# Attention over blocks of 32 keys in 32x32 tiles of TensorE, instead of blocks of 64 keys

### Which function is being tuned?

```python
z = jnp.einsum('bhqd,bhkd->bhqk', qh, kh) / math.sqrt(nd)      # B=32, H=16, T=128, nd=8
z = jnp.where(jnp.tril(ones(T, T)), z, -jnp.inf)
attn = jax.nn.softmax(z, axis=-2)                              # over queries
out = jnp.einsum('bhqk,bhkd->bhqd', attn, vh)
x = x + tanh(g_xattn) * (out.reshape(B, T, D) @ Wc.T + bc)     # q from layernorm(x), k and v from ctx
h = square(relu(layernorm(x) @ W_fc.T)); y = h @ W_proj.T
x = x + tanh(g_ffn) * spikes_of_5_steps(y) / 5
```

### Which lines change?

Keys are cut into four blocks of 32 instead of two of 64. Four heads, those of one row group of q and k, stand over one another in the 128 partitions, and block t meets the queries from 32 t on (128, 96, 64 and 32 of them). Masks and scores are written by tiles of 32 rows and 32 columns, one for each of four heads and two row groups; v's projection by tiles of 128 rows and 32 columns. Counted in matmuls, a unit has 8 masks of 128 columns (2 of 256 before) and 32 score matmuls (8 before); attention times v stays at 16 matmuls per sequence, with other widths; v's projection has 64 per group of four sequences (16 before). The exponentials stay at 16 per sequence. The maxima are four reductions per unit (two before). Weighted v is one GpSimd instruction of 512 elements per partition (two of 128 before), no longer padded with zeros. The rows of the output projection's weights are put in order by eight small loads.

```diff
+KEYS = 32
+BLOCKS = T // KEYS
+WIDTHS = [T - KEYS * t for t in range(BLOCKS)]
+PROBS_AT = [GROUPS * sum(WIDTHS[:t]) for t in range(BLOCKS)]
...
-            sp.dma_start(late_sb[:], w_late).then_inc(late_loaded, 16)
+            n = 2 * ND
+            for h in range(H // 2):
+                at = (h % TILES * 2 + h // TILES) * n
+                sp.dma_start(wc[h * n:(h + 1) * n, :], w_late[at:at + n, 0:D]).then_inc(late_loaded, 16)
+            sp.dma_start(late_sb[:, D:], w_late[:, D:]).then_inc(late_loaded, 16)
...  exps(u)
-                for high in range(2):
+                for t in range(BLOCKS):
                     for b in range(UNIT):
-                        for i in range(2):
...
+                        r = p * UNIT + b
+                        c = t * GROUPS + r
+                        first = PROBS_AT[t] + r * WIDTHS[t]
+                        e = act.activation(probs[s % 2][:, first:first + WIDTHS[t]],
+                                           scores_of(p)[:, b, t * T:t * T + WIDTHS[t]], ACT.Exp,
+                                           bias=neg_max[:, s % 2, t, r:r + 1], accum_out=row_sum[:, s % 2, c:c + 1])
...  weigh_v(s)
-                for high in range(2):
-                    dst = v_pad[s % 2][:, high * PAIRS * VP:(high + 1) * PAIRS * VP]\
-                        .rearrange("p (r c) -> p r c", c=VP)[:, :, VP // 2:].rearrange("p r (a d) -> p r a d", a=2)
-                    m = pool.tensor_tensor(dst, v_all[:, s, :].rearrange("p (r a d) -> p r a d", a=2, d=ND),
-                                           inv_sum[:, high, :, :].unsqueeze(3).to_broadcast([T, PAIRS, 2, ND]), ALU.mult)
+                pool.tensor_tensor(v_pad[s % 2][:].rearrange("p r (j d) -> p r j d", d=ND),
+                                   v_all[:, s, :].rearrange("p (r d) -> p r d", d=ND).unsqueeze(2)
+                                   .to_broadcast([T, BLOCKS * GROUPS, SHARE, ND]),
+                                   inv_sum[:].unsqueeze(3).to_broadcast([T, BLOCKS * GROUPS, SHARE, ND]), ALU.mult)\
+                    .then_inc(v_pad_ready, 1)
...  project_v(g)
-                    for half in range(2):
-                        for head, rows in ((0, half), (1, 1 - half)):
-                            dst = ps[rows * HALF:(rows + 1) * HALF, i * D:(i + 1) * D]
-                            m = pe.matmul(dst.rearrange("p (r a d) -> p r a d", a=2, d=ND)[:, :, head, :],
-                                          ctx_all[:, at + half * HALF:at + (half + 1) * HALF],
-                                          wv.rearrange("k (r a d) -> k r a d", a=2, d=ND)[:, :, head, :],
+                    for t in range(BLOCKS):
+                        for j in range(SHARE):
+                            m = pe.matmul(ps[j * KEYS:(j + 1) * KEYS, i * D + t * KEYS:i * D + (t + 1) * KEYS],
+                                          ctx_all[:, at + t * KEYS:at + (t + 1) * KEYS],
+                                          wv.rearrange("k (g j d) -> k g j d", j=SHARE, d=ND)[:, :, j, :],
                                           start=True, stop=True)
...  scores(u)
-                for b in range(UNIT):
-                    diag = scores_of(p)[:, b, :].rearrange("p (j q) -> p j q", q=T)[:, :, 0:HALF]
-                    pe.matmul(diag, ident_bf[:], tri[:], start=True, stop=False, skip_group_check=True)
-                for high in range(2):
+                for j in range(SHARE):
                     for b in range(UNIT):
                         rows = slice((p * UNIT + b) * ROWS, (p * UNIT + b + 1) * ROWS)
-                        keys = k_all[rows, s * T + high * HALF:s * T + (high + 1) * HALF]
-                        for place in range(2):
-                            j = 1 - place if high else place
-                            dst = scores_of(p)[place * HALF:(place + 1) * HALF, b, :].rearrange("p (j q) -> p j q", q=T)
-                            m = pe.matmul(dst[:, 2:4, 0:HALF] if high else dst[:, 0:2, :], keys,
-                                          q_apart[rows, g % QRING, j:SHARE:2, at + high * HALF:at + T],
+                        dst = scores_of(p)[j * KEYS:(j + 1) * KEYS, b, :].rearrange("p (t q) -> p t q", q=T)
+                        pe.matmul(dst[:, :, 0:KEYS], ident_bf[rows, rows], tri[rows, :, :], start=True, stop=False,
+                                  skip_group_check=True)
+                for t in range(BLOCKS):
+                    for j in range(SHARE):
+                        for b in range(UNIT):
+                            rows = slice((p * UNIT + b) * ROWS, (p * UNIT + b + 1) * ROWS)
+                            m = pe.matmul(scores_of(p)[j * KEYS:(j + 1) * KEYS, b, t * T:t * T + WIDTHS[t]],
+                                          k_all[rows, s * T + t * KEYS:s * T + (t + 1) * KEYS],
+                                          q_apart[rows, g % QRING, j, at + t * KEYS:at + T],
                                           start=False, stop=True, skip_group_check=True)
...  attend(s)
-                for high in range(2):
-                    for place in range(2):
-                        for tile in range(TILES):
...
+                for t in range(BLOCKS):
+                    for r in range(GROUPS):
+                        first = PROBS_AT[t] + r * WIDTHS[t]
+                        m = pe.matmul(o_ps[r * ROWS:(r + 1) * ROWS, t * KEYS:], v_pad[s % 2][:, t * GROUPS + r, :],
+                                      probs[s % 2][:, first:first + WIDTHS[t]], start=(t == 0), stop=(t == BLOCKS - 1),
+                                      skip_group_check=True)
...  maxes(u)
-                dve.tensor_reduce(neg_max[:, s % 2, p * 4:p * 4 + 4].rearrange("p (b j) -> p b j", b=UNIT),
-                                  blocks[:, :, 0:2, :], AX_X, ALU.max, negate=True)
-                dve.tensor_reduce(neg_max[:, s % 2, PAIRS + p * 4:PAIRS + p * 4 + 4].rearrange("p (b j) -> p b j", b=UNIT),
-                                  blocks[:, :, 2:4, 0:HALF], AX_X, ALU.max, negate=True).then_inc(max_ready, 1)
+                for t in range(BLOCKS):
+                    m = dve.tensor_reduce(neg_max[:, s % 2, t, p * UNIT:(p + 1) * UNIT],
+                                          scores_of(p)[:, :, t * T:t * T + WIDTHS[t]], AX_X, ALU.max, negate=True)
+                m.then_inc(max_ready, 1)
```

More of the change, by code:

```diff
@@ L23 @@
 STEPS = 5
-HALF = T // 2
-PAIRS = H // 2
 TILES = 4
-VP = 32
+KEYS = 32
+BLOCKS = T // KEYS
 PG = 4
@@ L39 @@
 GROUPS = H // SHARE
+WIDTHS = [T - KEYS * t for t in range(BLOCKS)]
+PROBS_AT = [GROUPS * sum(WIDTHS[:t]) for t in range(BLOCKS)]
+PROBS = GROUPS * sum(WIDTHS)
 UNIT = 2
@@ L103, in gated_block_kernel @@
         centre = sb("centre", [128, 128])
-        tri = sb("tri", [T, 4 * HALF], BF16)
-        head_here = sb("head_here", [T, 2, 2])
+        tri = sb("tri", [T, BLOCKS, KEYS], BF16)
+        head_here = sb("head_here", [T, SHARE])
+        bv_here = sb("bv_here", [T, GROUPS * ND])
         minus_half = sb("minus_half", [128, PG])
@@ L128, in gated_block_kernel @@
         q_apart = sb("q_apart", [D, QRING, SHARE, PG * T])
[L131 to L136, removed]
+        neg_max = sb("neg_max", [T, 2, BLOCKS, GROUPS])
+        row_sum = sb("row_sum", [T, 2, BLOCKS * GROUPS])
+        inv_row = sb("inv_row", [T, BLOCKS * GROUPS])
+        inv_sum = sb("inv_sum", [T, BLOCKS * GROUPS, SHARE])
+        probs = [sb(f"probs{i}", [T, PROBS]) for i in range(2)]
+        v_pad = [sb(f"v_pad{i}", [T, BLOCKS * GROUPS, SHARE * ND]) for i in range(2)]
         attn_t = sb("attn_t", [D, T])
@@ L183, in gated_block_kernel @@
         mask_ready = sem("mask_ready")
-        v_pad_zeroed = sem("v_pad_zeroed")
         heads_set = sem("heads_set")
+        bv_placed = sem("bv_placed")
         q_zeroed = [sem(f"q_zeroed{i}") for i in range(QRING)]
@@ L404, in _ @@
             last.then_inc(ident_ready, 1)
[L405 to L409, removed]
+            for j in reversed(range(SHARE)):
+                m = tri[0:(j + 1) * KEYS, :, :]
+                f = pool.affine_select(out=m, in_=m, compare_op=ALU.is_ge, fill=MASKED, base=j * KEYS,
+                                       pattern=[[0, BLOCKS], [1, KEYS]], channel_multiplier=-1)
+                if j:
                     f.then_inc(filled, 1)
-                    pool.wait_ge(filled, 2)
+                    pool.wait_ge(filled, 1 + SHARE - j)
                 else:
@@ L422, in _ @@
             m.then_inc(xn1_ready, 1)
-            for t in v_pad:
-                last = pool.memset(t[:], 0.0)
-            last.then_inc(v_pad_zeroed, 1)
             def rstd1_of(g):
@@ L470, in weigh_v @@
                     pool.wait_ge(heads_set, 1)
-                    pool.wait_ge(v_pad_zeroed, 1)
                 else:
@@ L475, in weigh_v @@
                     pool.wait_ge(v_ready, s // PG + 1)
-                pool.tensor_tensor(inv_sum[:], inv_row[:].rearrange("p (l r) -> p l r", l=2).unsqueeze(3)
-                                   .to_broadcast([T, 2, PAIRS, 2]),
```

(38 more changed lines are left out.)

### Where does the old version spend its time?

One profiled execution on the slowest core, in us unless ns is written; L12 is line 12 of the kernel. 1 busy time (PEld: TensorE's weight loads), 2 busy tenths in 40 slices (PEclk: granted clock), 3 DMA queues, 4 the chain that ended last, 5 costly groups with the idle time before them and its releaser, 6 DMA issues.

```text
span 229.5 us, 8484 instructions
## 1 busy us (share of the span) xinstructions
PE 214.7 (94%) x3032; PEld 149.4 (65%) x3036; DVE 182.3 (79%) x546; ACT 190.4 (83%) x1069; POOL 121.8 (53%) x259
## 2 busy tenths in 40 slices
PE   7999989899999999999999999999999998889984
PEld 3356556567667676667667676667667676657973
DVE  5598967666879887988879987988878887767775
ACT  3198999989898989989898989999898989999630
POOL 4574372568434764658634764668534344545510
PEclk9999999999999999999999999999999999999999
DMA  5991100010001000010001000110001000000012
GB/s 170 316 368 65 49 4 0 4 49 0 3 6 46 26 26 1 26 46 16 17 0 49 26 26 1 27 46 22 8 1 49 27 24 3 26 0 27 0 26 69
DMA packets 8665, 9.71 MB, mean 42 GB/s; under 512 B 944, under 2 KB 6448, under 8 KB 8496
## 3 DMA queue, kind: packets, MB, share of 16 engines
q1 hardware_dynamic: 8480, 8.98, 12.2%
q10 hardware_dynamic: 144, 0.20, 0.3%
HBM read 5.11 MB, written 2.10 MB: 31 GB/s over the span
## 4 chain that ended last, share of the span: by engine, by line
PE 57%; ACT 31%; issue 6%; DVE 3%; DMA 1%; SPq 0%; DVEq 0%
ACT probs L352 30%; PE s_ps L597 13%; PE f_ps L642 12%; PE a_ps L612 10%; PE s_ps L589 6%; PE n_ps L655 3%; PE m_ps L559 3%; PE n_ps L630 2%; DMA ctx_all<-in_ctxT 1%; DVE count L915 1%; PE n_ps L739 1%; PE s_ps L663 1%; PE a_ps L621 1%; PE f_ps L545 1%; PE s_ps L762 1%
## 5 line engine op out<-in xcount | busy, mean ns | idle before, releaser
L352 ACT ACTIVATE probs<-s_ps,neg_max 128x128 f32<-128x128 f32 (+1 forms) x512 | 165.6, 386 | 1.2 <-DVE neg_max L863 1.0
L352 ACT ACTIVATION_READ_ACCUMULATOR probs<-s_ps,neg_max 128x1 f32 x512 | 129.1, 253 | 0.0
L861 DVE TENSOR_REDUCE neg_max<-s_ps 128x4 f32<-128x512 f32 x64 | 44.3, 691 | 29.6 <-PE s_ps L597 29.4
L597 PE MATMUL s_ps<-q_apart,k_all 32*64 32x256 f32 (+1 forms) x1024 | 56.3, 334 | 0.0
L597 PEld LDWEIGHTS s_ps<-q_apart,k_all 32*64 32x64 f32 x1024 | 32.6, 131 | 21.9 <-issue 13.7
L476 POOL TENSOR_TENSOR inv_sum<-inv_row,head_here 128x32 f32<-128x32 f32 x32 | 7.7, 241 | 73.2 <-DVE inv_row L870 73.2
L589 PE MATMUL s_ps<-tri,ident_bf 128*128 128x256 bf16 x128 | 24.9, 277 | 8.0 <-ACT probs L352 7.2
L360 ACT ACTIVATE relu<-f_ps 128x512 f32<-128x512 f32 x28 | 16.9, 602 | 17.9 <-PE f_ps L642 17.9
L642 PE MATMUL f_ps<-x_t,wfc_c 128*128 128x256 f32 x112 | 30.2, 392 | 0.0
L655 PE MATMUL n_ps<-late_sb,hidden 128*128 128x128 f32 x208 | 30.1, 288 | 0.0
L612 PE MATMUL a_ps<-probs,v_pad 128*32 128x64 f32 (+1 forms) x1024 | 27.8, 249 | 0.5 <-DVE x_all L879 0.5
(11 more groups left out here) (139 smaller groups left out, 265.5 us busy)
## 6 DMA issues: line engine op xcount, KB each, us to landing
out<-x_all SPq DMA_DIRECT2D x15, 128.0 KB, 1.8
q_apart<-q_full SPq DMA_DIRECT2D x28, 64.0 KB, 1.9
ctx_all<-in_ctxT SPq DMA_DIRECT2D x1, 1536.0 KB, 13.9
late_sb<-in_w_late SPq DMA_DIRECT2D x1, 576.0 KB, 6.4
ctx_all<-in_ctxT SPq DMA_DIRECT2D x2, 256.0 KB, 4.3
x_all<-in_x SPq DMA_DIRECT2D x1, 256.0 KB, 5.3
qkv_sb<-in_w_qkv ACTq DMA_DIRECT2D x1, 193.0 KB, 2.9
x_all<-in_x SPq DMA_DIRECT2D x1, 192.0 KB, 4.0
```

The source lines that it names most:

```text
L352: e = act.activation(probs[s % 2][:, start:start + w], src, ACT.Exp, bias=neg_max[:, s % 2, c:c + 1], accum_out=row_sum[:, s % 2, c:c + 1])
L597: m = pe.matmul(dst[:, 2:4, 0:HALF] if high else dst[:, 0:2, :], keys, q_apart[rows, g % QRING, j:SHARE:2, at + high * HALF:at + T], start ...
L861: dve.tensor_reduce(neg_max[:, s % 2, p * 4:p * 4 + 4].rearrange("p (b j) -> p b j", b=UNIT), blocks[:, :, 0:2, :], AX_X, ALU.max, negate= ...
```

### What were the times without the change?

| | |
|---|---|
| time, median of 3 (lowest to highest) | 233.61 us (231.14 to 235.27) |
| the profiled execution: time / span | 231.61 us / 229.5 us |
| TensorE matmul busy (PE) | 214.7 us (94%), 3032 instructions |
| weight load busy (PEld) | 149.4 us (65%), 3036 instructions |
| ScalarE busy (ACT) | 190.4 us (83%), 1069 instructions |
| VectorE busy (DVE) | 182.3 us (79%), 546 instructions |
| GpSimd busy (POOL) | 121.8 us (53%), 259 instructions |
| chain that ended last | PE 57%, ACT 31%, issue 6%, DVE 3% |
| granted TensorE clock | full in all 40 slices |

### What was expected?

The prediction took the chain of waits and a nearly unpausing TensorE as bounds; about 0.6 us per step over some 27 steps gave 16 us, tempered by a likeliest pair floor near 10 ns to 10 us less: 223.5 us, range 213 to 247.

### Faster or slower?

Run time went up by 8.9%.

The kernel takes 252.19 us (median of four, 251.43 to 253.77) against 232.44 us: a ratio of 1.0885, 95% interval 1.0795 to 1.0975. It is slower by about 20 us; the profiled span went from 229.5 to 249.6 us.

What follows compares the result with a forecast made beforehand.

Steps and rivals of the forecast that it cites:

- the price of a pair of load and matmul: TensorE's weight load plus matmul: fastest pace shown about 17 ns, floor unknown below that, near 10 ns taken as likeliest.
- eight tiles would work at a time: Scores on TensorE: about 1 ns per column divided by tiles running together, so 64 instructions of 80 columns take 0.64 us.
- mask and scores: TensorE per step: masks fall by about 0.2 us, scores from 0.81 to 0.64 us.
- attention times v from 0.80 to 0.69: TensorE per step: attention times v was to fall from 0.80 to 0.64 us.
- the exponentials of a unit: ScalarE does 256 columns fewer per step at 0.74 ns each: 0.19 us less, half of it on the chain.
- 0.61 was added up: Chain of waits per step: 0.16 + 0.2 + 0.16 + 0.09, about 0.6 us, over some 27 steps 16 us.
- v's projection was mis-sized: TensorE, one step of four: 1.08 us before, expected to stay at 1.0 us after the finer cut.
- A slip in the working: Scores on TensorE: at 12 ns a pair they were said to take 0.83 us, leaving about 8 us gained.
- The strongest way to the other side: Pairs never under 17 ns: scores 1.09 us, v's projection 2.2 us, about 245 us; slower overall had chance 0.33.

### Why was the prediction wrong?

The forecast was 223.5 us, 10 us less, within 213 to 247; the measured time is 252.2 us, slower.

- The main cause of the slowdown is the supply of TensorE's instructions. The change more than doubles them (from 745 to 1800 loads and matmuls per group of four sequences), they come in blocks of 256, and a kernel that did nothing but tiny matmuls at its end got one block per 3.45 to 3.73 us, though TensorE ran it in 1.18 us: the next packet of instructions came in only after the block had run, and the next block started 1.25 to 1.4 us after its packet. With v's projection alone put back into matmuls of 64 columns the whole loss was gone: 229.7 us, a ratio to before of 0.992 instead of 1.0885.
- The step that failed is the price of a pair of load and matmul. The prediction saw that the pairs multiply, and took their cost as a pace from one to the next inside a burst, 17 ns at worst and 10 ns likely. Inside a burst that was near: 64 score pairs take 0.84 us, 13 ns each, and the 128 pairs of v's projection 1.23 us, under 10 ns each. Sustained, a pair costs 27 to 29 ns, and no row of a burst can show it. The page of before had the clue that was not read: 24 packets of instructions with 0.39 MB, so 16 KB a packet, and 6068 loads and matmuls in them.
- That eight tiles would work at a time, at about 1 ns per column, fits: the 5120 columns of a unit's scores, 0.64 us by that rule, took 0.74 us in the chain, where four tiles would need 1.28. The gains had the right sign and were too large: mask and scores went from 1.20 to 0.99 us (forecast about 0.85), attention times v from 0.80 to 0.69 (0.64), the exponentials of a unit from 2.69 to 2.59 (2.60). Together that is 0.42 us per step where 0.61 was added up, and the steps without a gap show it: about 5.9 to 6.1 us where they took 6.3 to 6.5. Over 27 steps, as an estimate, it would have been 11 us and not 16. v's projection was mis-sized, 1.23 us for an expected 1.0, though its 128 pairs at the likeliest floor of 10 ns already make 1.28. A slip in the working did not matter: 64 pairs at 12 ns are 0.77 us, not the 0.83 that stands there, which is 13 ns a pair.
- Where the gain went: the gaps sit where pairs bunch. v's projection (128 pairs in 1.2 us) and the masks and scores behind it (72 pairs in 1.0 us) ask for 200 pairs in about 2.2 us, and the supply gives 128 in 3.5 us; the steps at or right behind a later v projection took 7.5 to 10.1 us instead of 6.4 to 6.5. On the average of a group the supply just keeps up: 900 pairs a group are 7.0 blocks, 24 to 26 us, for 24.3 us of matmuls.
- The strongest way to the other side was said to be a floor of 17 ns a pair, with 245 us. The side was right and the mechanism was not: a fixed floor would have made the scores of every step slower (1.09 us against 0.81), and most steps became faster.
- The half clock (about 34 us of the span at 1.2 GHz) is a part of the loss, but by the runs a consequence of the standing. Keeping TensorE busy ahead of the first scores left the time at 251 us, and the clock then fell behind the next gap; with v's projection put back the mean granted clock was 0.960 to 0.993, where it had been 0.932 to 0.959. Nor does the time follow the clock: the kernel's four executions had 0.932, 0.959, 0.952 and 0.953 for 251.4, 252.9, 251.5 and 253.8 us, so the one with the most half clock was the fastest. How the 20 us divide between standing and running slowly after it was not measured apart. An estimate from the steps: at the later v projections the two gaps that were followed by full clock cost 1.9 and 2.2 us, the four followed by half clock 2.5 to 3.6, about 0.9 us more each, so the clock has some 4 of those 15.9 us. For the 7.6 us of the opening, most of it at half clock, the division stays open.
- It is the sum that hurts, not one cut: v's projection cut finely in the old kernel costs 6.7 us (ratio 1.029, interval 1.019 to 1.039), beside the fine scores 22 us.
- Without its v projection the change is worth little: 0.8% (ratio 0.992), less than the spread of that kernel's executions, though the steps of the main loop are faster. In that kernel's profile the first six steps lost 5.3 us, and the rest of the loop gained 3.6 us. With the masks whole as well the gaps were gone and a group of four steps took 24.88 us instead of 25.75, of which TensorE worked for 24.40: even with the supply out of the way the finer scores saved 0.22 us per step.

The Trainium skill, "Runtime: NRT & Kernel Launch", section "Instruction fetch mechanics", says that instructions come in blocks of 16 KiB, 256 of them, and that crossing a block's end is "mostly hidden". The trace agrees with the blocks (57 packets of 16 KB, bursts of 256), and it was hidden before the change, with no such wait above 0.2 us; with tiles this small it is not, 2.0 to 2.6 us of standing at each end when pairs follow without pause.

### What carries over to other kernels?

Before cutting matmuls into finer tiles, count the loads and matmuls of each stretch, not only their columns: here 128 pairs that follow one another cost about 3.5 us however small they are, so a float32 matmul (two pairs) has to be worth some 55 ns of TensorE's time on average. A short burst can run ahead of that: 206 tiny pairs, behind a stretch of large matmuls, ran before the first stop. Look at stretches as well as averages: a stage that issues a few hundred pairs at once runs dry even where the mean is covered. A wait named "issue" in the middle of a row of equal matmuls, at spacings of 256 instructions, is its mark.

### What did the runs show of the hardware that was not expected?

- One block of 256 instructions per 3.45 to 3.73 us on TensorE (tiny matmuls): 1.18 us to run it, then 1.1 us in which the next packet of 16 KB comes in, then 1.25 us of silence before the next block starts (1.4 us in the changed kernel).
- At the start, while the opening loads fill the DMA engines (share 1.06 of them at 364 GB/s in the window shown), a gap in TensorE's instructions lasted 4.0 us, against 2.0 to 2.6 on quiet queues.
- The granted clock fell from 1.00 to 0.50 behind a gap of 1.8 us, at 92.8 us, and was back at 1.00 at 96.2 us; the gap of 1.93 us at 64.1 us was followed by 1.00.
